# An in-place PSUM exponential in the first softmax, and another order of the pipelined steps

## The diff under test

The scratch tile p0 is gone: one exponential over 128x64 writes over the scores in PSUM, and the division is done by two 64x64 scalings from PSUM into the diagonal blocks of p0n, whose other blocks are zeroed once. The steps in the lists of TensorE, VectorE, ScalarE and GpSimd stand in another order, with other offsets k. The bias's split, the low parts of the gate's weights and the bias's product stand later, and so do the split of the dense weights and the numbering of the slots.

```diff
         nmax0, sum0, rs0 = sb("nmax0", 1), sb("sum0", 1), sb("rs0", 1)
-        p0, p0n, p0T = sb("p0", P), sb("p0n", P), sb("p0T", P)
+        p0n, p0T = sb("p0n", P), sb("p0T", P)
...
             gp = nc.gpsimd
-            gp.memset(p0[:, :], 0.0).then_inc(s_init, 1)
+            gp.memset(p0n[:, :], 0.0).then_inc(s_init, 1)
...
             def body(do):
-                do(expand_self, 2)
-                do(slot_of, 3)
-                do(rstd_h1, 3)
-                do(rstd_x1, 1)
+                do(slot_of, 4)
                 do(expand_cross, 2)
                 do(rotate2, 1)
                 do(fuse, 0)
                 do(rstd_fused, 0)
-
-            turns(pool, body, 4)
+                do(expand_self, 1)
+                do(rstd_x1, 0)
+                do(rstd_h1, 2)
+
+            turns(pool, body, 5)
...
             sc.activation(gw_hi[:, D:2 * D], B[2][:, 0:D], ACT.Copy).then_inc(s_hi, 1)
-            act.wait_ge(s_vec, 80)
             act.wait_ge(s_init, 14)
-            sc.activation(bias_w[:, :], hid[:, 0:D], ACT.Copy).then_inc(bias_split, 1)
-            act.wait_ge(bias_split, 1)
-            sc.activation(bias_w[0:1, :], bias_raw, ACT.Copy).then_inc(bias_split, 1)
-            sc.activation(ones_w[:, :], nhalf[:, :].to_broadcast([P, P]), ACT.Copy, scale=-2.0).then_inc(bias_split, 1)
+
+            def bias_high(j, p):
+                if once(j):
+                    sc.activation(bias_w[:, :], hid[:, 0:D], ACT.Copy).then_inc(bias_split, 1)
+                    act.wait_ge(s_vec, 80)
+                    act.wait_ge(bias_split, 1)
+                    sc.activation(bias_w[0:1, :], bias_raw, ACT.Copy).then_inc(bias_split, 1)
+                    sc.activation(ones_w[:, :], nhalf[:, :].to_broadcast([P, P]), ACT.Copy, scale=-2.0).then_inc(bias_split, 1)
...
                 after(act, p0n_done, j)
-                for b in range(2):
-                    r = slice(64 * b, 64 * b + 64)
-                    last = sc.activation(p0[r, r], B[0][r, 0:SEQ], ACT.Exp, bias=nmax0[r, :], accum_out=sum0[r, :])
-                last.then_inc(p0_done, 1)
+                sc.activation(B[0][:, 0:SEQ], B[0][:, 0:SEQ], ACT.Exp, bias=nmax0[:, :], accum_out=sum0[:, :]).then_inc(p0_done, 1)
...
             def body(do):
+                do(copy_kT, 2)
+                do(copy_ckT, 2)
+                do(copy_qT, 2)
+                do(copy_cv, 2)
+                do(square_x1, 1)
+                do(catt_high, 4)
+                do(copy_h1T, 3)
                 do(l_of_v, 2)
                 do(square_h1, 3)
-                do(copy_h1T, 3)
-                do(mlp_high, 0)
-                do(square_x1, 1)
+                do(x1_high, 1)
                 do(x_high, 0)
                 do(copy_cqT, 3)
-                do(exp_self(0), 2)
-                do(l_of_k, 1)
                 do(exp_self(1), 2)
                 do(exp0, 0)
+                do(bias_high, 0)
                 do(split_qkv(0), 0)
+                do(split_qkv(1), 0)
+                do(exp_self(0), 2)
+                do(copy_pT(1), 2)
                 do(copy_pT(0), 2)
+                do(mlp_high, 1)
+                do(l_of_k, 1)
                 do(l_of_q, 1)
                 do(split_dense, 1)
-                do(copy_pT(1), 2)
                 do(exp_cross(0), 3)
                 do(context_high, 0)
                 do(exp_cross(1), 3)
+                do(att_high, 2)
                 do(copy_p2T(0), 3)
+                do(tanh, 0)
                 do(copy_p2T(1), 3)
-                do(tanh, 0)
-                do(split_qkv(1), 0)
-                do(att_high, 2)
                 do(square_fused, 0)
-                do(copy_qT, 1)
-                do(copy_kT, 1)
-                do(catt_high, 3)
-                do(copy_ckT, 1)
-                do(copy_cv, 1)
-                do(x1_high, 0)
-
-            turns(act, body, 4)
+
+            turns(act, body, 5)
...
             n_masks = step[0]
-            dve.wait_ge(s_hi, 1)
-            ve.tensor_tensor(wg1_lo[:, :], wg1, wg1_hi[:, :].bitcast(F32), ALU.subtract)
-            ve.scalar_tensor_tensor(gw_lo[:, 0:D], wmT, 0.5, gw_hi[:, 0:D].bitcast(F32), ALU.mult, ALU.subtract)
-            ve.tensor_tensor(gw_lo[:, D:2 * D], B[2][:, 0:D], gw_hi[:, D:2 * D].bitcast(F32), ALU.subtract).then_inc(s_read, 1)
-            dve.wait_ge(s_vec, 80)
-            dve.wait_ge(bias_split, 2)
-            ve.tensor_tensor(bias_lo, bias_raw, bias_w[0:1, :].bitcast(F32), ALU.subtract).then_inc(bias_split, 1)
             dve.wait_ge(s_init, 14)
+
+            def gate_low(j, p):
+                if once(j):
+                    dve.wait_ge(s_hi, 1)
+                    ve.tensor_tensor(wg1_lo[:, :], wg1, wg1_hi[:, :].bitcast(F32), ALU.subtract)
+                    ve.scalar_tensor_tensor(gw_lo[:, 0:D], wmT, 0.5, gw_hi[:, 0:D].bitcast(F32), ALU.mult, ALU.subtract)
+                    ve.tensor_tensor(gw_lo[:, D:2 * D], B[2][:, 0:D], gw_hi[:, D:2 * D].bitcast(F32), ALU.subtract).then_inc(s_read, 1)
+
+            def bias_low(j, p):
+                if once(j):
+                    dve.wait_ge(s_vec, 80)
+                    dve.wait_ge(bias_split, 2)
+                    ve.tensor_tensor(bias_lo, bias_raw, bias_w[0:1, :].bitcast(F32), ALU.subtract).then_inc(bias_split, 1)
...
                 ve.tensor_copy(slot_i[:, :], slot[:, :]).then_inc(s_ready, 1)
-            def shift(n, h, bank, ready, m, m_done, done):
+            def shift(n, h, bank, ready, m, m_done, done, first=0):
                 dve.wait_ge(ready[h], n)
                 s3 = bank[:, :].rearrange("p (h k) -> p h k", h=HH)
                 ms = m[:, h * HH:(h + 1) * HH]
                 ve.tensor_reduce(ms, s3, AX.X, ALU.max).then_inc(m_done, 1)
-                dve.wait_ge(m_done, 2 * n + h - 1)
+                dve.wait_ge(m_done, 2 * n - 1 + (h != first))
...
                 after(dve, p0T_ready, j)
-                ve.tensor_tensor(p0n[:, :], p0[:, :], rs0[:, :].to_broadcast([P, P]), ALU.mult).then_inc(p0n_done, 1)
+                for b in range(2):
+                    r = slice(64 * b, 64 * b + 64)
+                    last = ve.tensor_scalar(p0n[r, r], B[0][r, 0:SEQ], rs0[r, 0:1], None, ALU.mult)
+                last.then_inc(p0n_done, 1)
...
                 def step(j, p):
-                    shift(j + 1, h, B[3 + h], s_sc, mx, mx_done, sub_done)
+                    shift(j + 1, h, B[3 + h], s_sc, mx, mx_done, sub_done, first=1)
...
             def body(do):
-                do(mlp_low, 1)
+                do(scale_xW, 1)
+                do(shift_self(0), 3)
+                do(max0, 1)
+                do(gate_low, 1)
+                do(norm0, 1)
+                do(bias_low, 1)
+                do(shift_cross(0), 4)
+                do(shift_cross(1), 4)
+                do(copy_p0T, 1)
+                do(split_qkv(0), 1)
+                do(split_qkv(1), 1)
+                do(add_vk, 2)
+                do(add_vq, 2)
+                do(divide_self, 3)
+                do(context_low, 1)
+                do(mlp_low, 2)
+                do(att_low, 3)
+                do(gate_context, 1)
+                do(read_tables, 1)
+                do(read_counts, 1)
+                do(rotate1, 2)
+                do(rotate, 2)
                 do(add_dense, 3)
+                do(divide_cross, 4)
                 do(norm_x1, 1)
                 do(catt_low, 4)
-                do(x1_low, 1)
                 do(add_cross, 4)
                 do(add_vv, 2)
-                do(shift_self(0), 2)
-                do(scale_xW, 0)
+                do(x1_low, 1)
+                do(split_dense, 2)
+                do(x_low, 0)
                 do(shift_self(1), 2)
-                do(max0, 0)
-                do(read_tables, 0)
-                do(x_low, 0)
-                do(add_vk, 1)
-                do(norm0, 0)
-                do(shift_cross(0), 3)
-                do(copy_p0T, 0)
-                do(shift_cross(1), 3)
-                do(add_vq, 1)
-                do(context_low, 0)
-                do(split_qkv(0), 0)
-                do(rotate1, 1)
-                do(divide_self, 2)
-                do(rotate, 1)
-                do(gate_context, 0)
-                do(read_counts, 0)
-                do(split_qkv(1), 0)
-                do(att_low, 2)
-                do(divide_cross, 3)
-                do(split_dense, 1)
-                do(number_slots, 1)
+                do(number_slots, 3)
...
                        lambda: pe.wait_ge(xlo_done, j + 1), end=False)
-                if once(j):
-                    pe.wait_ge(s_l0, 48)
-                    pe.wait_ge(bias_split, 4)
-                te.matmul(B[2][:, D:2 * D], ones_w[:, :], bias_w[:, :], start=False, stop=False, skip_group_check=True)
...
             def gate_ctx(j, p):
+                if once(j):
+                    pe.wait_ge(s_l0, 48)
+                    pe.wait_ge(bias_split, 4)
```

(51 more changed lines are left out.)

## The computation

```python
# layer 0
memory_proj = jnp.einsum('bme,de->bmd', memory, W_mem)
scores = jnp.einsum('bnd,bmd->bnm', hidden_states, memory_proj) / jnp.sqrt(jnp.float32(D))
attn = jax.nn.softmax(scores, axis=-1)
memory_context = jnp.einsum('bnm,bmd->bnd', attn, memory_proj)
gate_input = jnp.concatenate([hidden_states, memory_context], axis=-1)
gate = jax.nn.sigmoid(jnp.einsum('bnf,df->bnd', gate_input, W_gate) + b_gate)
x = _rmsnorm(hidden_states + gate * memory_context, norm_w)
...
# layer 1, vm: per token, which expert's weights
mixed = jnp.where(vm, rms_norm(x, ln_in_w) @ v_qkv, rms_norm(x, ln_in_w) @ l_qkv)
...
ctx = sdpa(q, k, v, causal=True)            # 16 heads of 16, after rotary
h = x + jnp.where(vm, ctx @ v_dense, ctx @ l_dense)
...
h = h + cctx @ cdense_w                     # cctx: cross-attention, 16 heads of 8
mi = rms_norm(h, ln_post_attn_w)
out = h + jnp.where(vm, silu(mi @ v_gate) * (mi @ v_up) @ v_down, silu(mi @ l_gate) * (mi @ l_up) @ l_down)
```

## Baseline

| | |
|---|---|
| median of 3 runs | 918.83 us (916.61 to 918.91) |
| profiled execution, its own time | 919.71 us |
| its span in the trace | 917.9 us |
| busy PE, PEld | 833.0 us (91%), 680.4 us (74%) |
| busy DVE | 644.6 us (70%) |
| busy POOL | 501.0 us (55%) |
| busy ACT | 475.3 us (52%) |

### Profiler output for the unedited kernel

How to read it: one execution, slowest core, us unless ns; L and a number is a source line. 1 busy time by engine, 2 the same in 40 slices (tenths; PEclk the granted TensorE clock), 3 DMA queues, 4 the chain that set the end, 5 groups by cost and what they waited for, 6 DMA issues and landing times.

```text
span 917.9 us, 23552 instructions
## 1 busy us (share of the span) xinstructions
PE 833.0 (91%) x7263; PEld 680.4 (74%) x7264; DVE 644.6 (70%) x1331; ACT 475.3 (52%) x1333; POOL 501.0 (55%) x1026
## 2 busy tenths in 40 slices
PE   4589999999999999999999999999759999999994
PEld 3366777777777767776777777677449999999994
DVE  3668887888888888888888888887525454544541
ACT  3346665566665665655666656665423343433441
POOL 1445555655556555556555565546335666666662
PEclk7789999999999999999999999999869999999998
DMA  6011111211111211112111111110001111111110
GB/s 213 27 34 46 41 40 41 61 50 41 38 38 48 55 50 38 38 38 63 49 41 38 38 54 54 45 38 16 22 24 36 35 40 34 40 40 35 39 40 17
DMA packets 49981, 40.74 MB, mean 44 GB/s; under 512 B 17728, under 2 KB 47362, under 8 KB 49954
## 3 DMA queue, kind: packets, MB, share of 16 engines
q1 hardware_dynamic: 45730, 31.84, 12.4%
q0 software_dynamic: 4224, 8.56, 3.0%
HBM read 25.14 MB, written 8.55 MB: 37 GB/s over the span
## 4 chain that ended last, share of the span: by engine, by line
PE 49%; DVE 22%; issue 9%; ACT 7%; DMA 6%; SPq 3%; POOL 2%; ACTq 0%; POOLq 0%; DVEq 0%
PE bank L1106 30%; PE bank L1113 8%; DMA mlp_raw<-in_mlp_w 4%; DVE mx L875 4%; DVE rot L952 4%; PE bank L1256 4%; DVE p0n L907 2%; ACT p L603 2%; DVE x L926 2%; ACT probs L662 2%; PE bank L1240 2%; PE bank L1090 2%; DVE bank L877 2%; DVE qk L937 2%; DVE att L885 1%
## 5 line engine op out<-in xcount | busy, mean ns | idle before, releaser
L463 POOL TENSOR_TENSOR rot<-qk,trig 128x256 f32<-128x256 f32 x64 | 58.5, 933 | 112.7 <-DVE qk L937 112.7
L875 DVE TENSOR_REDUCE mx<-bank 128x8 f32<-128x512 f32 x128 | 87.4, 683 | 8.2 <-PE bank L1240 4.1
L877 DVE TENSOR_TENSOR bank<-bank,mx 128x512 f32<-128x512 f32 x128 | 89.5, 700 | 4.4
L409 POOL TENSOR_TENSOR tick<-nhalf 1x1 f32<-1x1 f32 x261 | 53.8, 206 | 66.1 <-DVE probs L1056 42.1
L1106 PE MATMUL bank<-mlp_hi,dense_hi 128*128 x264 | 87.6, 335 | 1.4 <-DVE dense_lo L1050 1.1
L1113 PEld LDWEIGHTS bank<-cst,probs 128*128 128x128 f32 x512 | 58.9, 141 | 40.3 <-issue 24.3
L1106 PE MATMUL bank<-qkv_hi,x1hi 128*128 128x512 f32 x192 | 85.3, 444 | 0.0
L1106 PE MATMUL bank<-mlp_lo,dense_hi 128*128 x264 | 84.3, 321 | 0.0
L1113 PE MATMUL bank<-cst,probs 128*128 128x128 f32 x512 | 81.3, 282 | 2.8 <-ACT probs L688 2.5
L481 POOL TENSOR_TENSOR kexp<-ckT,cst 128x1024 f32<-128x1024 f32 x32 | 60.9, 1904 | 42.1 <-PE bank L1304 40.8
L417 POOL TENSOR_TENSOR rstd<-v,nhalf 128x1 f32<-128x1 f32 x129 | 72.7, 563 | 10.1
(11 more groups left out here) (221 smaller groups left out, 2449.5 us busy)
## 6 DMA issues: line engine op xcount, KB each, us to landing
xcT<-in_xcT SPq DMA_DIRECT2D x32, 192.0 KB, 2.4
vbd<-v_row SPq DMA_DIRECT2D x128, 34.0 KB, 1.9
mlp_raw<-in_mlp_w SPq DMA_DIRECT2D x32, 134.0 KB, 2.4
xin<-in_x SPq DMA_DIRECT2D x32, 128.0 KB
h_rows<-h SPq DMA_DIRECT2D x32, 128.0 KB, 1.8
vbd<-cv_row SPq DMA_DIRECT2D x128, 18.0 KB
cin<-in_ctx SPq DMA_DIRECT2D x32, 64.0 KB
mlp_lo<-in_qkv_w SPq DMA_DIRECT2D x2, 768.0 KB, 7.6
```

Source lines behind the costliest of these rows:

```text
L409: gp.tensor_tensor(tick[:, n:n + 1], nhalf[0:1, :], nhalf[0:1, :], ALU.add)
L463: gp.tensor_tensor(dst[:, :, lo:lo + HD // 2], src[:, :, hi:hi + HD // 2], trig[:, HD + lo:HD + lo + HD // 2].unsqueeze(1).to_broadcast([P ...
L875: ve.tensor_reduce(ms, s3, AX.X, ALU.max).then_inc(m_done, 1)
L877: ve.tensor_tensor(s3, s3, ms.unsqueeze(2).to_broadcast([P, HH, SEQ]), ALU.subtract).then_inc(done[h], 1)
```

## On the chip

New time over old: 0.9818, so faster.

The changed kernel takes 901.12 us in the median of four runs (900.07 to 903.04), the kernel before, timed beside it, 918.22 us: a ratio of 0.9818 with an interval of 0.9801 to 0.9836. The profiled execution of the changed kernel took 900.07 us, with a span of 898.2 us.

The account below looks back on a forecast made before the run. The prediction took TensorE, nearly full in the loop over 32 pairs, as the limit: 918.8 - 18 (idles filled) - 3 (start) = 897.8, about 898 us; range 878 to 922 us.

Parts of the forecast that it names:

- VectorE's lost time in the scaling: First softmax in the pair loop: scaling of 1409 ns a pass becomes about 0.4 us, so VectorE gains about 1.0 us.
- The loss on the other side: Pair loop: GpSimd wait falls on the next VectorE step, softmax steps stand directly behind each other; 0.4 us more, 931 us.
- ScalarE "isn't the limit": First softmax: ScalarE does one exponential in place of two of 304 ns, but was not counted as the limit.
- The order fills TensorE's idles: Pair loop: new order moves consumers further behind VectorE producers, filling 0.6 of 1.1 us idle a pass; 30 passes, 18 us.
- floor of 878 us: Lower end of the forecast range: the pair loop without any TensorE idle.
- The one-off steps: Kernel start: bias's low-part store (5.16 us), projection weights' splitting (1.46 us) and slot numbering overlap with other work; gain 3 us.

## Looking back

### Why the time was forecast right and its sources only in part

The main cause of the gain is the softmax in PSUM, and nothing else in the change. With the softmax changed alone, in the old order, the kernel took 895.6 us against 918.8 us before (ratio 0.9744). The whole change reached 901.1 us. The new order with the old softmax took 949.9 us. The softmax gains in two ways: its scaling no longer waits for GpSimd, since it reads PSUM, and one exponential stands in the chain in place of two.

*VectorE's lost time in the scaling.* The prediction put it at 1.0 us a pass, with 0.4 us for the two new scalings, for which it had no row. They took 0.57 us: the traces show 1409 ns before and 566 ns after, 0.84 us. What held the scaling was GpSimd. In 29 of 32 passes it began inside a GpSimd expansion of 1.9 us, and it ended 0.15 us after the expansion each time; in the three passes without an overlap it took 0.29 us. The proof that its operands in SBUF, and not its form or size, expose it to this is the kernel with two 64x64 scalings from the scratch in SBUF: 1.58 us for the pair and 928.1 us, where the same pair from PSUM took 0.58 us inside the same expansion and the kernel 907.2 us. The Trainium skill, SBUF — State Buffer, section "Who interferes with whom", says that VectorE and GpSimd share a pair of ports that whoever issues first keeps for its whole instruction, that a VectorE instruction with two SBUF inputs (against a GpSimd instruction that reads SBUF), or one in a two-port mode, needs it, and that one outside those modes with at most one SBUF input does not. The traces agree: of the steps that began inside an expansion, those with two inputs in SBUF were held (the old scaling, 1.40 us, and the normalization of x, 1.29 us with the softmax changed alone, against 0.475 us without an overlap). The scaling of 64x64 from SBUF, with one tensor and one factor per row, was held too; whether it ran in a two-port mode is not shown. Not held were the scalings and maxima that read PSUM, and the reciprocal of one column in SBUF (0.16 us in all 32 passes before, 29 of them inside an expansion).

*The loss on the other side.* The prediction's way to a slower kernel was that the wait on GpSimd would fall on the next VectorE step. The wait was real, but it didn't move. The next step is the maximum of a bank in PSUM, and it took 0.69 us inside the rest of the expansion, as elsewhere. The other half of this way, that the new order makes the pass longer by putting the softmax's steps directly behind each other, did come true, but only with the old softmax in it: 0.85 us more a pass (20.23 us) and 949.9 us.

*ScalarE "isn't the limit".* This step failed. Its busy share, 55.49 of 92 us, said so only on average. Where the first softmax stands, VectorE waits for the exponential (5.4 us of idle in front of the reciprocal from 230 to 414 us before), and the second exponential with its read of the sum is 0.4 us in the chain. With everything in PSUM but two exponentials the kernel took 907.2 us. So the scaling from PSUM is worth about 11.9 us (919.1 to 907.2), and the single exponential about 11.6 us (907.2 to 895.6; the latter two ran on different chips, and their ratios, 0.9875 and 0.9744, say 1.3%, the same). The 11.9 us are what is left of 20.9 us for the place of the scores (928.1 to 907.2), since the form of two scalings in place of one cost 8.9 us by itself while they read SBUF.

*The order fills TensorE's idles.* This step failed too, although TensorE's idle did fall from 5.6% to 2.1% and the 0.78 us a pass looks like the forecast 0.6 us. In the old order with the new softmax a pass is 18.59 us, in the new order 18.60 us. With the bias's product, which the change moves as well, back at its old place behind the gate's first products (and the one-off steps back in front), a pass of the new order is 18.49 us. So the order gave 0.10 us a pass at most, and the moved product, the only other step of every pass that differs, probably took it back. The new order did remove the hold on the normalization of x, which leaves VectorE 71 instead of 79 us busy of 92, but that time bought nothing more in the pass: TensorE's idle is 2.1% in one order and 3.1% in the other at equal length of pass. Nor is the loop without TensorE idle a fixed floor: by the traces, TensorE was busy 18.3 us of a pass before and 18.0 us with the softmax changed alone. (The prediction's floor of 878 us doesn't come out of its own numbers either: 1.1 us times 30, and the 3 us of the start, lead to about 883 us.)

Outside the steady passes the changed kernel is behind the kernel with the softmax changed alone. In the profiled spans, 898.2 and 894.4 us, the last pair's scaling of xW comes 1.8 us later (590.6 and 588.8 us), of which 1.6 us are there at the eighth pair, and the drain and all behind it take 2.0 us longer (307.6 and 305.6 us). The medians differ by 5.5 us, more than the 3.8 us of the spans, because the profiled execution was the fastest of the changed kernel's four and the slowest of the other's. Part of this may be the clock and not the order: over the span TensorE's granted clock was 0.981 to 0.983 in the four executions with the softmax alone and 0.968 to 0.977 with the whole change. From 20 to 40 us it was 1.00 in one trace (the upper level, 2.4 GHz) and 0.67 in the other (in part the lower level, 1.2 GHz), with TensorE busy 13.0 and 14.4 us of these 20. The kernel before took 917.2 to 918.0 us in the executions with a granted clock of 0.982 or more and 919.3 to 920.0 us in those with 0.967 or less, about 2 us. How the loss divides between the two isn't settled.

*The one-off steps: 3 us forecast.* About 2 us came, but they don't show in the time. With most of the one-off steps and the bias's product put back in front, the fourth pair's scaling of xW started at 71.9 us instead of 69.8, and yet the changed kernel took 900.5 us instead of 901.1, as its passes were shorter by 0.11 us, 2.7 us in 24 of them. The order itself fills the pipeline later: in the four kernels of the old order, with these steps in front, the fourth pair's scaling of xW starts at 68.4 to 69.8 us. So what the moved steps gain, the order had lost. Against the kernel before, the normalization of the first pair's x begins at 24.14 instead of 26.53 us. The bias's transfer, however, still stands in the first chain (4.49 us after, 5.16 us before), and the numbering of the slots only moved into the next turns.

*The sum.* 898 us was forecast and 901.1 us measured. That they are so near is luck, because errors cancelled. The softmax's gain of 23 us was put at a share of VectorE's 1.0 us, without ScalarE's part. The order, which was to turn that share into time, gave nothing that was left in the passes of the changed kernel, and the span of the changed kernel came out 3.8 us longer than with the softmax changed alone.

### What to carry to other kernels

When a VectorE step takes several times what its size asks, lay it beside GpSimd's timeline. If it ends right behind a long GpSimd step, move one operand to PSUM, where the data often lie already, before touching the order. A changed order and a shortened chain have to be tried apart: here the order and the moved steps hid a loss of about 4 to 5.5 us, part of it perhaps the clock's, behind a gain of 23, and with the old softmax they cost 31 us (949.9 against 918.8 us), where dependent steps of two engines stand directly behind each other. Two small moves in one experiment can hide each other as well, so look at the filling and at the length of a pass apart, and not at the time alone. An engine that is busy for 60% of a stretch can still hold half a gain where it answers another engine's step in the chain.

### What the runs showed of the hardware

The size of the held step hardly matters: it ends when GpSimd's step does, and a little after. A scaling of 64x64 from SBUF ended 0.05 us after GpSimd's step, one of 128x128 0.15 us and the normalization of 128x256 0.28 us after it, each less than the 0.25, 0.29 and 0.48 us that they take alone. Splitting the scaling into two made the kernel 1.0% slower (928.1 us).

The hold works both ways. In the changed kernel the normalization of x began at 306.01 us, 0.08 us ahead of the expansion of the keys, and took 0.47 us, while the expansion took 2.15 us instead of 1.91 us:

```profile
306.09 2.15 POOL L472 TENSOR_TENSOR kself<-kT,cst 128x1024 f32<-128x1024 f32 x1 [0.38 <-ACT kT L588]
...
306.01 0.47 DVE L936 SCALAR_TENSOR_TENSOR x<-fused,rstd,normw_bc 128x256 f32<-128x256 f32 x1
```

A start earlier by a tenth of a microsecond so decides which engine loses, and by how much: 0.24 us for GpSimd here, 0.7 to 0.8 us for VectorE in the old order (means of 1.20 us before and 1.26 us with the softmax changed alone, against 0.475 us).
